# Layer norm rows of three batches normalised on GpSimd instead of VectorE, at the head of a batch's first slot

### Which function is being tuned?

```python
def _layernorm(x, axis=-1, eps=1e-05):
    m = jnp.mean(x, axis=axis, keepdims=True)
    v = jnp.var(x, axis=axis, keepdims=True)
    return (x - m) / jnp.sqrt(v + eps)

def attn(x, ...):                      # W' = W + 0.5 * (A B), the LoRA update
    q, k, v = (_split(lora_linear(x, W, b, Bm, Am)) for each of q, k, v)
    scores = jnp.einsum('bhqd,bhkd->bhqk', q, k) * SCALE
    out = jnp.einsum('bhqk,bhkd->bhqd', jax.nn.softmax(scores, axis=-1), v)
    return lora_linear(out, Wo, bo, Bo, Ao)

def ffn(x, ...):
    h = silu(x @ w_gate) * (x @ w_up)
    return _sparsify_2to4(h) @ w_down

x = x + attn(_layernorm(x), ...)
x = x + ffn(_layernorm(x), ...)
```

### Which lines change?

For batches 1, 2 and 3 the four `normalise` operations of the next layer norm leave VectorE's slot 0. GpSimd does the same arithmetic on the same tiles, all four in a row, as the first thing in its slot 0, after its own inverse deviation of the end of the slot before and ahead of the slot's adds. Slot 0 of batch 0 and all other layer norms stay on VectorE, at the same units as before.

```diff
-NORMALISE_AT = {3: (0,), 10: (1,), 11: (2,), 14: (3,)}
 BN0_AT, AGGR0_AT, NORMALISE0_AT = {2: (0, 1), 3: (2, 3)}, 3, {7: (0,), 10: (1,), 11: (2,), 14: (3,)}
@@ GpSimd, for n in range(NG)
                 if slot in (1, 2) and b:
                     for t in range(2 * slot - 2, 2 * slot):
                         add_bias(b - 1, t)
+                if slot == 0 and b:
+
+                    pool.wait_ge(rstd_ready, b + 3)
+                    for t in range(TT):
+                        nc.gpsimd.tensor_scalar(x_in[:, t, :], x_in[:, t, :], mv[:, t, 0:1], rstd[:, t:t + 1],
+                                                ALU.subtract, ALU.mult).then_inc(xn_ready, 1)
                 for kt in range(1, KK):
@@ VectorE, for n in range(NG), for u in range(UNITS)
-                    if slot == 0:
-                        for t in (NORMALISE_AT if n else NORMALISE0_AT).get(u, ()):
-                            normalise(b + 1, t)
+                    if n == 0:
+                        for t in NORMALISE0_AT.get(u, ()):
+                            normalise(1, t)
```

### What did one profiled run look like?

One profiled execution on the slowest core, in us unless ns is written; L12 is line 12 of the kernel. 1 busy time (PEld: TensorE's weight loads), 2 busy tenths in 40 slices (PEclk: granted clock), 3 DMA queues, 4 the chain that ended last, 5 costly groups with the idle time before them and its releaser, 6 DMA issues.

```text
span 961.0 us, 11958 instructions
## 1 busy us (share of the span) xinstructions
PE 931.9 (97%) x4416; PEld 672.4 (70%) x4416; DVE 623.5 (65%) x753; ACT 357.0 (37%) x577; POOL 311.1 (32%) x241
## 2 busy tenths in 40 slices
PE   5998999999999999999999999999999999999998
PEld 3664455655555555567888888888888888888886
DVE  6766777677777777785777546644745565457437
ACT  3345655456545655565312322212312123221120
POOL 4446777577767775785100000000000000000000
PEclk9999999999999999999999999999999999999999
DMA  6512423352335236521301301002000002010012
GB/s 251 132 44 67 110 68 88 88 154 67 88 89 154 67 89 165 154 78 44 110 1 44 88 0 44 1 1 66 23 20 24 1 23 66 1 44 6 39 44 88
DMA packets 27304, 65.66 MB, mean 68 GB/s; under 512 B 4720, under 2 KB 4976, under 8 KB 25456
## 3 DMA queue, kind: packets, MB, share of 16 engines
q1 hardware_dynamic: 26592, 64.25, 23.4%
q10 hardware_dynamic: 656, 0.66, 0.2%
HBM read 32.25 MB, written 7.34 MB: 41 GB/s over the span
## 4 chain that ended last, share of the span: by engine, by line
PE 88%; DVE 9%; POOL 1%; ACT 1%; DMA 1%; issue 1%; DVEq 0%; POOLq 0%
PE bank L373 15%; PE bank L374 14%; PE bank L375 14%; PE max_banks L373 9%; PE max_banks L375 9%; PE max_banks L374 9%; PE bank L494 6%; PE bank L526 5%; DVE neg_max L1049 4%; PE max_banks L508 2%; PE max_banks L540 1%; DVE x_in L1028 1%; PE max_banks L482 1%; PE bank L474 1%; PE bank L482 1%; DVE gu_lo L1107 1%
## 5 line engine op out<-in xcount | busy, mean ns | idle before, releaser
L920 ACT ACTIVATE probs<-bank 128x512 f32<-128x512 f32 x256 | 152.2, 597 | 125.2 <-PE bank L494 124.9
L783 POOL TENSOR_TENSOR p_sum<-p_sum,probs 128x512 f32<-128x512 f32 x128 | 174.8, 1390 | 17.0 <-ACT probs L920 15.8
L1049 DVE TENSOR_REDUCE neg_max<-max_banks 128x4 f32<-128x2048 f32 x64 | 146.6, 2291 | 45.3 <-PE max_banks L508 44.9
L783 POOL TENSOR_TENSOR p_sum<-probs 128x512 f32<-128x512 f32 x64 | 82.8, 1325 | 97.0 <-PE max_banks L540 85.1
L494 PE MATMUL bank<-stack 97*128 97x512 f32 x256 | 110.6, 436 | 0.5 <-ACT probs L920 0.5
L494 PEld LDWEIGHTS bank<-stack 97*128 97x128 f32 x256 | 48.5, 190 | 62.5 <-ACT probs L920 36.5
L1225 DVE TENSOR_TENSOR h<-max_banks,silu 128x512 f32<-128x512 f32 x30 | 20.7, 691 | 92.7 <-PE max_banks L375 92.6
L800 ACT ACTIVATE hT_hi<-h 128x2048 fp32r<-128x2048 f32 x15 | 28.8, 1917 | 133.4 <-PE bank L375 85.1
L373 PE MATMUL bank<-xn2T_hi,gu_hi 128*128 128x512 f32 x192 | 74.8, 390 | 0.0
L373 PE MATMUL max_banks<-xn2T_hi,gu_hi 128*128 128x512 f32 x192 | 74.8, 390 | 0.0
L375 PE MATMUL max_banks<-xn2T_hi,gu_lo 128*128 128x512 f32 x192 | 74.7, 389 | 0.0
(11 more groups left out here) (173 smaller groups left out, 1966.7 us busy)
## 6 DMA issues: line engine op xcount, KB each, us to landing
stack<-qk_parts SPq DMA_DIRECT2D x192, 128.0 KB, 2.4
gu_raw<-w_gu_in SPq DMA_DIRECT2D x16, 512.0 KB, 3.6
x_in<-x_in SPq DMA_DIRECT2D x8, 512.0 KB, 5.2
x_res<-x_in SPq DMA_DIRECT2D x16, 256.0 KB, 3.0
dn_raw<-w_down_in SPq DMA_DIRECT2D x4, 1024.0 KB, 4.7
x_dram<-x_res SPq DMA_DIRECT2D x12, 256.0 KB, 2.3
x_in<-x_dram SPq DMA_DIRECT2D x6, 512.0 KB, 8.5
y<-x_dram SPq DMA_DIRECT2D x3, 1024.0 KB, 7.4
```

Source lines behind the costliest of these rows:

```text
L783: nc.gpsimd.tensor_tensor(p_sum[:, j, :], a, probs[:, kt % 2, j, :], ALU.add)\
L920: nc.scalar.activation(probs[:, kt % 2, j, :], ps_s[u % 2][:], ACT.Exp, scale=SCALE)\
L1049: nc.vector.tensor_reduce(neg_max[:, n % 2, t:UNITS:TT], max_banks[:], AX.X, ALU.max, negate=True)\
```

### How fast was the old version?

| | before |
|---|---|
| device time, median of 3 (lowest to highest) | 963.85 us (963.38 to 965.84) |
| the profiled execution's own time, its span | 963.0 us, 961.0 us |
| mean granted TensorE clock | 0.991 |
| PE busy | 931.9 us (97%) |
| DVE busy | 623.5 us (65%) |
| ACT busy | 357.0 us (37%) |
| POOL busy | 311.1 us (32%) |
| chain that ended last | PE 88%, DVE 9%, POOL 1%, ACT 1%, DMA 1%, issue 1% |

### Did it help?

The edit hardly moved the run time (-0.31%).

| | before | after |
|---|---|---|
| device time, median (lowest to highest) | 964.57 us (961.34 to 966.24, 20 runs) | 961.62 us (956.24 to 965.71, 20 runs) |
| the profiled execution's own time, its span | 963.0, 961.0 us | 960.68, 958.8 us |
| DVE busy | 623.5 us | 610.1 us |
| POOL busy | 311.1 us | 335.0 us |
| PE busy | 931.9 us | 933.8 us |

Ratio 0.9969, 95% interval 0.9955 to 0.9982: faster by 0.3%, some 3 us where 4.8 us were forecast. The scatter is news too: the times after spread over 9.5 us, those before over 4.9 us.

The account below looks back on a forecast made before the run. The prediction took slot 0 of batches 1 to 3 as bound by TensorE except for one 1.6 us hole each; closing them gave 963.85 - 4.8 = about 959.1 us. It predicted 959.2 us, between 957.6 and 962.6 us.

Parts of the forecast that it names:

- 4.8 us were forecast: Around unit 12 of slot 0, batches 1 to 3: TensorE's three waits close wholly, 3 x 1.6 = 4.8 us.
- its sum: Whole kernel: 963.85 us less 4.8 us of closed waits gives about 959.1 us, with nothing added for GpSimd's load.
- would just fit: GpSimd's 5.74 us pause in slot 0: four normalisations at the adds' rate, 5.04 us for four, just fit.
- the named danger: GpSimd in slot 0: normalisations overrun the pause by 4.3 us, late adds delay exponentials; about 973 us; slower: chance 0.07.
- way to the slower side: GpSimd's four take 10 us; exponentials from unit 8 held up, TensorE loses about 3 us net per slot 0; about 973 us.
- Nothing of it should reach the end: GpSimd's added load in slot 0: it fits the pause, tiles are wanted only in slot 1, so no end time added.
- The 959.2 us: Whole kernel: the predicted device time, between 957.6 and 962.6 us; chance 0.78 of faster by over 0.3%.

### Why was the prediction right in its direction and range, and what its sum had wrong?

**Main cause.** The kernel became faster because two normalisations left VectorE's queue between oT_lo and the low part of q, where TensorE waited 1.6 us for VectorE in each of three slots. This wait was 4.8 us before and is absent after. Moving the same four normalisations to an idle place on VectorE, with nothing on GpSimd, gave a ratio of 0.9936 (0.9913 to 0.9959); putting filler operations in their old place under the change brought 3.3 us of the wait back and the ratio to 1.0013 (0.9998 to 1.0027), 2.9 us above the changed kernel's median in the same round. The change as it stands showed only about 3 us in the median (ratio 0.9969, 0.9955 to 0.9982), because GpSimd, now without a gap, can hold up VectorE in a new place, at 6.2 to 7.7 us a time. Against the 6.2 us that the place on VectorE gained, 3 us are missing: about half a hold-up an execution, as an estimate from these figures.

**Closing the wait: the mechanism right, the size too small.** The forecast was that the low part would follow ScalarE's high part directly and that TensorE would find its bank free. The trace after shows it: 0.53 us of idle time on VectorE before it, none on TensorE. The forecast priced each closed wait at its own 1.6 us. Attention runs in slots of 16 units, and the wait lies at unit 12 of a batch's first slot, slot 0. From there to unit 12 of the next slot, the profiled executions differ by 3.20, 1.65 and 3.23 us in the three batches, 8.1 us in all, because in batches 1 and 3 the wait had been followed by a stretch at a granted clock of 0.50 (1.2 GHz) that cost as much again. How often that is so is not known, as one execution of the kernel before was read. The kernel with all four normalisations early on VectorE gained 6.2 us by its ratio (4.0 to 8.4); three variants whose traces show no hold-up (that one, the change with a gap forced in GpSimd's stream, and two of the four on each engine) measured 0.9936, 0.9959 and 0.9950, on average 0.5% or 5 us.

**The price on GpSimd: mis-sized.** The forecast took a normalisation at the rate of GpSimd's adds, 1.26 us, so that four "would just fit" a pause of 5.74 us. One took 2.07 us and four took 8.26 us. A tensor_scalar with two constants took 0.61 us, so the per-partition operands are the likely price; the arithmetic differed as well (multiply and add, not subtract and multiply), and no run separates the two. The Trainium skill, in "GPSIMD Engine Reference", section "Engine selection", calls one-input elementwise work on GpSimd roughly line-rate, in a comparison with VectorE. The 0.61 us fit that, beside the 0.48 us that a normalisation took on VectorE in its idle stretch; the 2.07 us do not.

**Late adds: the named danger, and by themselves harmless.** GpSimd's adds sum up exponentials, and an exponential of a later unit has to wait until its buffer has been added. The forecast's way to the slower side was adds that come late and hold up the exponentials from unit 8 on. They did come late, but 0.6 to 0.7 us of margin remained in each slot; with 1.2 us more on GpSimd exponentials did wait, and the fastest of ten executions was still 956.75 us. What the late adds did was to take away the gap behind the fourth of them.

**"Nothing of it should reach the end": wrong.** Running from its inverse deviation through the normalisations into the late adds, GpSimd has no gap when VectorE reaches its product of two SBUF tiles (o_raw and the reciprocal sums). In some executions the product gets in between two adds and takes 0.78 to 0.87 us. In others it stays shut out until GpSimd next stops: 5.74 to 5.83 us in an execution of 975.16 us, with three hold-ups (the medians of the kernel before are 963.4 to 964.6 us); one of 971.75 us had two, and those of 954.63 and 960.68 us had none. TensorE then waits 3.3 us, and its granted clock drops during or behind the wait to half, 1.2 GHz, for a stretch that costs 2.7 to 4.2 us more. With GpSimd made to stop before its third add until the product is done, the same load gave 957.55 to 960.44 us in five runs, and with two of the four normalisations on GpSimd, so that its adds came on time, 956.23 to 961.12 us in six. The change itself spread from 954.6 to 965.8 us in 32 runs, beside the two above. That its times of 962 to 966 us hold one hold-up each fits the price; no such execution was traced, so it is inferred. Up to about 961 us the spread is of another kind: the executions of 954.63 and 960.68 us, both without a hold-up, differ in their stretches at the lower clock elsewhere.

**What was luck.** The 959.2 us rest on two errors of opposite sign: the closed waits were worth more than 4.8 us, and the load on GpSimd was not free. The median of 20 executions, 961.62 us, lies in the forecast's range of 957.6 to 962.6 us, but it mixes executions with and without a hold-up: a second set of 12 had a median of 963.34 us (ratio 0.9983, 0.9961 to 1.0005), outside that range.

**The lock between the two engines.** In the kernel before, GpSimd's fourth add of the slot ended at 257.52 us and a pause of 0.27 us followed; the product, started at 257.37 us, took 0.69 us. The Trainium skill, in "SBUF — State Buffer", section "SBUF: two separate sides", says that a VectorE operation with two SBUF inputs and a GpSimd operation that reads SBUF take a shared port pair by an exclusive lock, for one whole instruction. The traces agree that they exclude each other: before the change and in the execution of 975.16 us alike, the product ended 0.54 us after GpSimd had stopped. But in the execution of 975.16 us the product waited through more than one instruction, five GpSimd adds in all (from the second of four to the sixth, 160.82 to 166.11 us), so a loser can lose again at each border between instructions.

**Left open.** What decides who gets in. In batch 1 the product came 2.21 us after the start of the first add in an execution where it got in (159.40 against 157.19 us), and 2.22 us after it where it was shut out (160.82 against 158.60 us); in batch 2 it came 2.29 us after it and got in, and 2.30 us after it and was shut out. Equal to the resolution of the rows, they ended 5 us apart.

### What carries over to other kernels?

Work moved to an idle engine must be priced by its own kind of instruction, and the idle time that it fills must be checked for what else it was good for: GpSimd's pause of 5.74 us kept its adds on time, and only adds on time left the short gap in which VectorE's two-input product could pass. A wait of TensorE must be priced with the slow clock that may follow it, here often about as much again, whether it is closed or opened. Before giving work to GpSimd, look whether the work can move within VectorE's own queue to a place where it idles; here that gave all of the gain, with no time above 960.6 us in six. When the times of a changed kernel spread wider than those before, read a fast and a slow execution, since a fast one alone showed nothing wrong.

### What did the runs show of the hardware that was not expected?

- A GpSimd tensor_scalar on 128x512 float32 took 2.07 us with two per-partition operands and 0.61 us with two constants; an add of two tiles took 1.26 us.
- A two-input VectorE operation can be starved across several back-to-back GpSimd instructions: 5.74, 5.75, 5.82, 5.83 and 7.01 us instead of 0.69 us at the same place before the change. While it was shut out, four GpSimd adds took 5.02 us; where it got in between, 5.46 us.
- Idle time of TensorE was often paid twice. Waits of 3.2 to 3.3 us in five hold-ups were each followed by 2.7 to 4.2 us more in a stretch at 1.2 GHz; of the three waits of 1.6 us before the change, two were followed by 1.6 us more, and one by nothing.
